# Attention head loop: where half of the value projection and the copy of the turned probabilities stand in the order of TensorE and VectorE

### What does this kernel compute?

```python
x = x + attn_a(layernorm(x), Wq, Wk, Wv, Wo)
...
def attn_a(x, Wq, Wk, Wv, Wo):
    q = (x @ Wq.T).reshape(b, s, H, DH)
    k = (x @ Wk.T).reshape(b, s, H, DH)
    v = (x @ Wv.T).reshape(b, s, H, DH)
    scores = einsum('bhqd,bkhd->bhqk', q, k) / sqrt(DH)
    scores = clip(scores, -1024.0, 1024.0) + alibi_mask(H, s, s)   # causal
    attn = softmax(scores, axis=-1)
    z = einsum('bhqk,bkhd->bqhd', attn, v)
    return einsum('bqhd,ohd->bqo', z, Wo.reshape(d, H, DH))
```

### What was edited?

In PE's loop the half value projection of the coming pair of heads moves from behind the output projection to ahead of the turn of the present head's probabilities. In DVE's loop the bias, the maximum and its negation of head h + 1 (`softmax_top`) now come ahead of the copy of head h's turned probabilities (`take_probsT`). No instruction is added or removed, and no buffer or semaphore changes.

```diff
@@ PE
                 else:
                     pe.wait_ge(v_ready, H // 2 - 1)
                     pe_stay_busy(nc, sh, vb[H // 2 % 2][:, :, :], 3)
+                if h + 2 < H:
+                    project_v((h + 2) // 2, h % 2)
                 turn(h)
                 if h + 2 < H:
                     project_qk(h + 2)
                 if h:
                     output(h - 1)
-                if h + 2 < H:
-                    project_v((h + 2) // 2, h % 2)
                 values(h)
@@ DVE
                 if h == 0:
                     low_vo(3)
-                take_probsT(h)
                 if h + 1 < H:
                     softmax_top(h + 1)
+                take_probsT(h)
                 if h + 4 < H:
                     low_vo(h + 4)
```

### Where does the old version spend its time?

How to read it: one execution, slowest core, us unless ns; L and a number is a source line. 1 busy time by engine, 2 the same in 40 slices (tenths; PEclk the granted TensorE clock), 3 DMA queues, 4 the chain that set the end, 5 groups by cost and what they waited for, 6 DMA issues and landing times. The chain is left out here.

```text
span 725.3 us, 12979 instructions; the slowest of 8 cores (718.4 to 725.3 us)
## 1 busy us (share of the span) xinstructions
PE 663.6 (91%) x4436; PEld 574.4 (79%) x4436; DVE 511.4 (71%) x1027; ACT 468.6 (65%) x1145; POOL 425.3 (59%) x321
## 2 busy tenths in 40 slices
PE   5899999998899999889999999995699999999898
PEld 4798869996668998679899977963588788788687
DVE  3778755555725555588888875449799999999544
ACT  3655456652227665556666646559899999999263
POOL 3444256652208663666666437700799899899483
PEclk9999999999999999999999999998799999999999
DMA  8434026671305566012222503715433333332050
GB/s 256 126 116 165 2 63 181 193 258 49 124 1 166 170 188 215 2 37 74 73 85 80 172 0 103 211 28 149 142 92 105 103 95 105 105 96 72 19 157 16
DMA packets 30868, 79.72 MB, mean 110 GB/s; under 512 B 4449, under 2 KB 5729, under 8 KB 30450
## 3 DMA queue, kind: packets, MB, share of 16 engines
q1 hardware_dynamic: 30802, 78.88, 35.7%
HBM read 78.47 MB, written 0.39 MB: 109 GB/s over the span
## 5 line engine op out<-in xcount | busy, mean ns | idle before, releaser
L2148 POOL TENSOR_TENSOR ss_hc<-ss_state,ss_crow 128x1024 f32<-128x1024 f32 x63 | 147.2, 2365 | 47.3 <-DMA ss_crow<-ss_c_rows 28.6
L215 POOL TENSOR_TENSOR f_w_l<-ffn_inputs,f_w_h 128x768 fp32r<-128x768 f32 x84 | 137.3, 1652 | 42.3 <-ACT f_w_h L755 42.3
L2233 DVE TENSOR_TENSOR_SCAN ss_state<-ss_decay,ss_dbu 128x1024 f32<-128x1024 f32 x64 | 141.9, 2268 | 4.5 <-PE ss_dbu L1987 4.4
L2012 PE MATMUL ss_y<-ss_hc,ident 128*128 128x256 f32 x512 | 119.6, 384 | 9.0 <-POOL ss_hc L2148 9.0
L2012 PEld LDWEIGHTS ss_y<-ss_hc,ident 128*128 128x128 f32 x512 | 95.1, 192 | 21.3 <-POOL ss_hc L2148 9.8
L2099 ACT ACTIVATE ss_decay<-ss_dt,ss_a_neg 128x256 f32<-128x256 f32 x256 | 106.6, 494 | 1.2 <-DVE ss_state L2233 1.2
L208 PE MATMUL f_gu<-f_x_h,f_w_h 128*128 128x256 f32 x336 | 97.4, 290 | 3.0 <-POOL f_w_l L215 2.1
L209 PE MATMUL f_gu<-f_x_l,f_w_h 128*128 128x256 f32 x336 | 95.0, 283 | 0.0
L210 PE MATMUL f_gu<-f_x_h,f_w_l 128*128 128x256 f32 x336 | 94.8, 282 | 0.0
L215 POOL TENSOR_TENSOR a_w_l<-attn_inputs,a_w_h 128x512 fp32r<-128x512 f32 x48 | 67.5, 1420 | 20.9 <-ACT a_w_h L1584 14.5
L755 ACT ACTIVATE f_w_h<-ffn_inputs 128x768 fp32r<-128x768 f32 x84 | 70.2, 845 | 1.2
(11 more groups left out here) (386 smaller groups left out, 1635.5 us busy)
## 6 DMA issues: line engine op xcount, KB each, us to landing
ffn_inputs<-in_f_w SPq DMA_DIRECT2D x84, 384.0 KB, 4.0
ss_crow<-ss_c_rows SPq DMA_DIRECT2D x64, 256.0 KB, 3.2
attn_inputs<-in_a_w SPq DMA_DIRECT2D x16, 640.0 KB, 4.9
attn_inputs<-in_a_w SPq DMA_DIRECT2D x16, 512.0 KB, 5.4
ffn_inputs<-in_f_hot SPq DMA_DIRECT2D x2, 704.0 KB, 10.0
attn_inputs<-in_rt_wqkvg SPq DMA_DIRECT2D x1, 1024.0 KB
attn_inputs<-in_rt_decay SPq DMA_DIRECT2D x1, 1024.0 KB, 11.9
attn_inputs<-in_rt_w_gate SPq DMA_DIRECT2D x1, 768.0 KB, 13.3
```

Of the source, the lines that this page charges most:

```text
L215: return nc.gpsimd.tensor_tensor(low, value, high.bitcast(F32), ALU.subtract)
L2012: last = nc.tensor.matmul(y[:, m, :], sh.ident[:, :], hc[:, k % DEEP, i, m, :], start=k == 0 and i == 0 and m == 0, stop=k == PAIRS - 1 an ...
L2148: nc.gpsimd.tensor_tensor(hc[:, i, 0:n, :, :], state[:, i, 0:n, :, :], crow[:, k % CROWS, 0:n, :].rearrange("p (i a) t -> p i a t", a=1).b ...
L2233: nc.vector.tensor_tensor_scan(state[:, i, :, :, :].rearrange("p i k t -> p (i k t)"), decay[:, i, :, :, :].rearrange("p i k t -> p (i k t)"),
```

### What were the times without the change?

| what | value |
|---|---|
| time, median of 3 runs | 740.36 us (738.56 to 740.96) |
| span of the profiled execution, slowest core | 725.3 us (cores 718.4 to 725.3) |
| 13 to 32 us of the span | PE busy 15.79, DVE 12.06, ACT 11.56, POOL 8.55 us |
| 32 to 85 us | PE busy 52.24, DVE 41.40, ACT 28.68, POOL 20.94 us of 53.00 |
| 85 to 100 us | PE busy 14.76, DVE 8.29, ACT 3.95, POOL 2.44 us |
| first and last turn of probabilities (L384) | 20.9 and 93.9 us |
| 35 to 84 us, PE's weight load for the turn waiting for POOL's probabilities | 4.7 us in 10 waits, longest 0.5 |
| the same stretch, DVE's inverse waiting for ACT's exponentials | 6.5 us in 11 waits |

### Faster or slower?

About level: a run takes 0.39% more time than it did.

The changed kernel takes 744.48 us (median; before 740.96 us in the same comparison). The ratio is 1.0039 with a 95% interval of 1.0026 to 1.0052: slower by 1.9 to 3.9 us. The forecast was 741.5 us, with the largest chance (0.54) on a time within 0.3% of before; the measured 0.39% lies just outside that, on the slower side, and inside the range of 738.5 to 744 us: on the 740.36 us that the forecast started from, the ratio makes 743.2 us.

What follows compares the result with a forecast made beforehand. The prediction took a chain over four engines, from turn to next turn, to bound the head loop at 4.80 us. With the two ends, 740.4 + 1.6 - 0.5 = 741.5 us, range 738.5 to 744.

Steps and rivals of the forecast that it cites:

- The loop keeps its 4.80 us a head: Steady head loop: neither moved piece is a link of the four-engine chain, so 4.80 us a head as before.
- the forecast's alternative on the fast side: Head loop: PE's order bounds it, so 0.4 us saved over 13 heads, 735 us; chance of faster 0.18.
- The first head costs 1.6 us: First head: turn waits behind value half for head 3's low weights; second turn about 1.6 us later, carried on.
- the way to a slower end: First head: PE idles over 2 us, clock falls back, projections at half rate, another 1 to 2 us, 743 us; slower 0.28.
- the last head gains 0.5 us: Last head: no q and k copies precede the exponentials, which wait for the maximum; it comes about 0.5 us earlier.
- The sum: Whole kernel: 740.4 + 1.6 - 0.5 = 741.5 us, no measurable change; within 0.3% given 0.54.

### Why was the prediction right on the loop and wrong on the end?

**The main cause.** The changed kernel is slower (ratio 1.0039, 1.0026 to 1.0052) because the new order hurts at the two ends of the head loop: in the traces 2.1 us in the first head, where the turn now stands behind a value half that waits for its weights, and 1.7 us in head 14, where the copy of the turned probabilities now stands behind the maximum and delays everything that TensorE has written behind it. It gains nothing in the middle because neither moved piece lies on the chain that closes a head. With TensorE's old order in head 0 and VectorE's in head 14 alone, and the new order everywhere else, the ratio to the kernel before is 1.0004 (0.9992 to 1.0017), and the attention takes 83.0 us in the traces as before, against 86.7 us with the change.

**The loop keeps its 4.80 us a head: right.** The forecast named as what closes a head the chain turn, query and key projection, copies of q and k, exponentials, inverse, normalisation, next turn. After the change the distance of two turns is 4.79 us; PE's wait ahead of the turn shrinks from 0.47 to 0.27 us and is not gone. Two cuts settle it: three of the six products of the value half left out changed nothing (4.79 us, PE's wait up by 0.35 us), while four of the key projection's products left out brought 4.34 us. A profile that shows PE busy for 52.24 of 53.00 us suggests a loop bound by PE, and the forecast's alternative on the fast side, 735 us, was that PE's order bounds the loop. The two cuts refute it: the busy time is made up of overlapping modelled ends, and a wait of 0.3 to 0.5 us stays in each head.

**The first head costs 1.6 us: right in mechanism, and in size on cores that the clock leaves alone.** The value half needs the low part of head 3's weights, and now the turn stands behind it. On the three cores of the changed kernel with the shortest first wait, the turn came 7.8 us behind the first scores (before at best 5.2), and the second turn 4.7 us later (before 5.7): 2.6 - 1.1 = 1.5 us. The average over all cores is 2.1 us. The rest, 0.6 us, goes with the granted clock, in two ways. The stretch of the first head on cores 3 and 6 of the changed kernel, and on core 5 in two halves (busy time and count of PE, PEld, DVE, ACT, POOL, granted clock, DMA share, GB/s):

```profile
16.00:24.00 8.00, 5.55 (x32) 5.15 (x31) 5.04 (x10) 4.19 (x11) 3.29 (x5) 0.79 0.58 215
```
```profile
16.00:24.00 8.00, 5.41 (x43) 5.00 (x42) 6.24 (x14) 4.33 (x12) 4.74 (x5) 1.00 0.73 218
```
```profile
16.00:20.00 4.00, 1.69 (x13) 1.29 (x11) 2.71 (x6) 3.84 (x11) 2.38 (x4) 1.00 0.90 269
20.00:24.00 4.00, 3.72 (x19) 3.72 (x20) 2.63 (x7) 0.00 (x0) 1.36 (x1) 0.57 0.44 153
```

Core 6 was at 2.4 GHz throughout, and its first turn came 7.9 us behind the first scores. Core 3 was at 1.2 GHz ahead of PE's wait, until about 19.5 us, and at 2.4 GHz behind it; its first turn came after 10.0 us. Four cores were late in this way (9.5 to 11.0 us), but so were four cores of the kernel before (6.7 to 6.9 us instead of 5.2). There the clock column reads 1.00, but core 7's products took 0.41 us each until 17.7 us and 0.28 us from then on. So this lateness does not come from the change.

Core 5 was at 2.4 GHz until PE had waited 2.6 us for the weights, and at 1.2 GHz behind the wait; its second turn came 5.5 us behind the first instead of 4.7. Core 7 did the same (a wait of 2.5 us) on top of a late start. This is what the forecast named as the way to a slower end (PE idles over 2 us, its clock falls back, another 1 to 2 us), and it held on two of the eight cores: against cores with the same kind of start they lost 1.4 and 2.0 us, 0.4 us on the average of eight (an estimate from these distances). With TensorE's move alone the start is 13.8 us against 11.8 before and nothing else in the attention changes, which gives this part 2.1 us.

The Trainium skill, "TensorE: Matmul & The Clock Gate", section "What's actually happening", says that the array runs at 1.2 or 2.4 GHz by how busy it has been of late; the two levels of these stretches agree, and the 0.81 measured behind this attention is neither of them.

The weight's low part itself took 1.37 us in the first head, where POOL worked on its own low parts all the while, and 0.68 us later, for instance from 58.53 us on core 6, where POOL had none in hand until 61.19. The Trainium skill, "SBUF — State Buffer", section "Who interferes with whom", says that a VectorE operation with two inputs in SBUF contends with a GpSimd operation that reads SBUF; the two rows, 20.38 to 23.35 for POOL and 20.83 to 22.20 for DVE on core 6, fit it (POOL's two took 2.97 us there and 1.28 us each later), but no run took the overlap away.

**That the last head gains 0.5 us: this step failed.** The forecast looked at the exponentials alone, which wait there for the maximum, and was right about them: they start 1.7 us behind the turn of head 14 instead of 2.5, 0.8 us earlier where 0.5 had been forecast, and the last probabilities are ready 0.8 us earlier. What it left out is what else the same move does to the same head: the copy of head 14's turned probabilities now comes behind the maximum, so the values of head 14 start 2.3 us behind the turn instead of 1.3; and the filler products, 2.74 us of PE's time written behind these values and ahead of the last turn, start and end one microsecond later with them. Before, they ended in the very moment at which the probabilities came; timeline of core 7 of the kernel before:

```profile
90.29 0.67 PE L393 MATMUL a_z_bank<-a_probsT,a_v 128*128 128x256 f32 x2
...
91.02 2.74 PE L242 MATMUL a_v_bank<-ident 128*128 128x512 f32 x6
...
92.84 0.82 POOL L509 TENSOR_SCALAR a_probs<-a_exps,a_inv 128x128 f32<-128x128 f32 x2 [3.90 <-DVE a_inv L554]
...
93.72 0.55 PE L384 MATMUL a_score<-ident,a_probs 128*128 128x128 f32 x3
```

The probabilities came at 93.66 and the turn at 93.72. On core 3 of the changed kernel the probabilities are ready at 95.20 and the turn starts at 96.92. The last interval went from 4.72 to 5.6 us on four cores, a loss of 0.9 where a gain of 0.5 had been put. With the fillers taken out of the changed kernel it is 3.92 us, so they are what holds the turn; with VectorE's move alone it is 6.03 us, and with TensorE's alone 4.72, so the move of the copy is what delays them.

On the other four cores the interval is 7.3 us. There PE fell to half rate in the values of head 14 and ran most of the fillers at it, which took 4.06 us on core 0; core 0 of the changed kernel, same columns:

```profile
91.00:94.00 3.00, 1.98 (x13) 1.69 (x12) 1.85 (x6) 1.08 (x5) 0.33 (x1) 0.87 0.00 0
94.00:97.40 3.40, 3.40 (x6) 1.43 (x6) 0.85 (x2) 0.00 (x0) 0.50 (x2) 0.61 0.00 0
```

PE had idled twice shortly before, 0.8 us ahead of head 14's turn (its weight load 1.2) and 1.0 us ahead of its values; no core of the kernel before, and none with one of the two moves alone, showed this in the last interval. It was seen only with both moves in, on four of eight cores, and once more on four of eight when half of the value half's products were left out of the changed kernel. The other four cores had the same two waits and kept the full clock, so the waits do not decide it alone; with four of the key projection's six products left out instead, and 0.5 us of wait ahead of the turn instead of 0.8, no core fell. What decides between the cores isn't settled. Averaged over the eight cores it makes half of the 1.7 us that the last interval lost.

**The sum.** Forecast 1.6 - 0.5 = +1.1 us. Measured in the traces, +2.1 at the start (1.5 of it as forecast, the rest clock) and +1.7 at the end (0.9 on every core, and on four a further 1.7 from the clock), less 0.1 behind the last turn, 3.7 us together on the average of the cores, inside the 1.9 to 3.9 us of the timed ratio. The direction of the small sum was right and the time lies in the forecast's range, but only because the first head's term outweighed the other: the sum was less than half of what was measured, the larger miss is the term of the last head (-0.5 forecast, +1.7 measured), and the outcome given the largest chance, no difference beyond 0.3%, did not come. A range of several microseconds around a sum of 1.1 us had room for a term of the wrong sign.

### What carries over to other kernels?

Before work is moved to fill a wait, follow the chain that closes one turn of the loop, from the wait back to itself: if the moved piece isn't a link of it, the loop stays as long as it was, however busy the engine looks. Then cost the first and the last turn of the loop by themselves, for both moved pieces: in-order engines make a piece that is harmless in the middle wait for data that isn't there yet at the start, and at the end it delays everything written behind it. Filler products are timed to a gap; whenever an order around them changes, compare their end with the moment at which the next real operand is ready.

### What did the runs show of the hardware that was not expected?

PE's granted clock fell to half for one stretch after two short waits of about one microsecond with work between them, on four of eight cores at the same place of the same program; the other four had the same waits and kept the full clock. A single wait of 2.5 to 2.6 us in the first head was followed by half rate on two of eight cores. In the kernel without fillers, in which PE idled 1.0 us ahead of head 14's values and then had little work, four of eight cores lost 0.7 to 2.0 us behind the last turn in the same way. And the granted clock also took a level between the two in a stretch behind this attention, 0.81 for some 140 us on cores 2 to 5 of the changed kernel. It is not the mean of longer stretches at the two: on core 5 it also reads 0.81 in single microseconds (210 to 211, 240 to 241, 310 to 311). It struck two cores of each die, while the other two of each read 0.97 to 1.00 from 180 to 300 us.
